# A graph attention layer on one core: adjacency through GpSimd's casting queue, all column blocks split in two f16 parts

### What does this kernel compute?

```
h   = relu(layernorm(x))                       # x: 8192 x 256, f32
Wh  = h @ W_w + W_b                            # 8192 x 256
e   = leaky_relu((Wh @ a1)[:, None] + (Wh @ a2)[None, :], 0.2)
att = softmax(where(adj > 0, e, -9e15), axis=1)  # adj: 8192 x 8192, int32, 0 or 1
out = x + att @ Wh
```

### What does the change do?

The adjacency transfers move from SyncE's queue to GpSimd's and have int32 as their source type and uint8 as their destination type; `cast` on ScalarE and the int32 buffer are gone, the byte buffer has 12 slots where it had 6, and the transposed buffer has two halves. The transfers of the first eight sets are issued between the additions that GpSimd makes in the projection. Every block is split in two f16 parts and `in_f32` is gone; since an edge is now the byte 1 and not 2^14 in fp8, the factor 2^14 goes into `high` and `low`. VectorE makes the masks of a unit one unit before its low part, and has one transpose behind each unit's low part.

```diff
-    NAT = 4
-    R8 = 6
+    R8 = 12
-        nat = sb("adj_rows", [P, NAT, SQ, 4 * QP * CW], I32)
-        rows8 = sb("adj_rows8", [P, R8, SQ, 4 * QP * CW], F8)
-        cols8 = sb("adj_cols8", [P, CW, R, 4], F8)
+        rows8 = sb("adj_rows8", [P, R8, SQ, 4 * QP * CW], U8)
+        cols8 = sb("adj_cols8", [P, 2, CW, R, 4], U8)
...
+            def load_adj(n):
+                if n >= R8:
+                    pool.wait_ge(s_T, n - R8 + 1)
+                s, k, m = n // NSET, n % NSET // SETS, n % SETS
+                for q in range(NQ):
+                    pool.dma_start(rows8[QP * q:QP * (q + 1), n % R8], adj_v[s, m, k, q]).then_inc(s_rows[n % R8], 16)
+
+            for b in range(NB):
+                add_wh(b, b % 2, b < 2)
+                if b >= SETS and b % 4 == 0 and b // 4 - 2 < SETS:
+                    load_adj(b // 4 - 2)
             pool.wait_ge(s_ext, 1)
             nc.gpsimd.partition_all_reduce(top[:, :], ext[:, :], P, RMAX).then_inc(s_top, 1)
+            for n in range(SETS, NSET * NS):
+                load_adj(n)
...
-                nc.scalar.activation(rows8[:, n % R8], nat[:, n % NAT], ACT.Relu, scale=EDGE, saturate=False).then_inc(s_cast, 1)
...
-                at, n = 2 * (i % RING), 1 if i % RING == LAST else 2
-                nc.scalar.copy(Et[:, at:at + n, 0, :], Wt[:, i % RING, 0:n, :]).then_inc(s_H, 1)
+                at = 2 * (i % RING)
+                nc.scalar.mul(Et[:, at:at + 2, 0, :], Wt[:, i % RING], SCALE).then_inc(s_H, 1)
...
             for g in range(NC * NS):
+                for i in range(NI):
+                    later, at = divmod(NI * g + i + RING, NI)
+                    after, turn = divmod(NI * g + i + 1, NI)
+                    if after < NC:
+                        x_high(NI * after + turn)
+                    if after < NC * NS:
+                        high(after, turn)
+                    if later < NC * NS:
+                        product(later, at)
...
-                dve.wait_ge(s_cast, n + 1)
-                if g:
-                    dve.wait_ge(s_M, NI * g)
+                dve.wait_ge(s_rows[n % R8], 16 * NQ * (n // R8 + 1))
+                if g > 1:
+                    dve.wait_ge(s_M, NI * (g - 1))
...
-                nc.vector.tensor_tensor(Et[:, at:at + n, 1, :], Wt[:, i % RING, 0:n, :], Et[:, at:at + n, 0, :],
-                                        ALU.subtract).then_inc(s_E, 1)
+                nc.vector.scalar_tensor_tensor(out=Et[:, at:at + 2, 1, :], in0=Wt[:, i % RING], scalar=SCALE,
+                                               in1=Et[:, at:at + 2, 0, :], op0=ALU.mult, op1=ALU.subtract).then_inc(s_E, 1)
...
+            weights(0, 0)
             for g in range(NC * NS):
+                start = g and g % NC == 0
+                for i in range(NI):
+                    if start and i == 2:
+                        finish(g // NC - 1, 0)
+                    if i + 1 < NI:
+                        weights(g, i + 1)
+                    elif g + 1 < NC * NS:
+                        weights(g + 1, 0)
+                    if start and i == 2:
+                        finish(g // NC - 1, 1)
+                    unit_low(g, i)
+                    if i < NI - 1:
+                        turn(g, i)
+                    if i == NI - 2:
+                        turn(g, i + 1)
...
             def unit(s, k, first):
-                if k % RING == LAST:
-                    ...
-                    for m in range(M):
-                        ins = in_f32(m, k)
-                    ins.then_inc(s_pn, 1)
                 pe.wait_ge(s_E, NK * s + (k + 1))
...
-                for e in range(1 if k % RING == LAST else 2):
+                for e in range(2):
                     for m in range(M):
                         for n in range(3):
                             ins = part(m, k, e, n)
```

### What did one profiled run look like?

One profiled execution on the slowest core, in us unless ns is written; L12 is line 12 of the kernel. 1 busy time (PEld: TensorE's weight loads), 2 busy tenths in 40 slices (PEclk: granted clock), 3 DMA queues, 4 the chain that ended last, 5 costly groups with the idle time before them and its releaser, 6 DMA issues.

```text
span 1668.4 us, 30392 instructions
## 1 busy us (share of the span) xinstructions
PE 1513.2 (91%) x12228; PEld 1300.3 (78%) x12228; DVE 1363.2 (82%) x1155; ACT 1492.5 (89%) x1223; POOL 44.0 (3%) x72
## 2 busy tenths in 40 slices
PE   3850998889999899989999899989999899989998
PEld 2740877778888788878888788878888788878887
DVE  4642889989888789897888788897888788888894
ACT  3665999999999799998999799989999799989992
POOL 0640000000000000000000000000000000000000
PEclk9985999999999999999999999999999999999999
DMA  9609998789999999989998899889999899989910
GB/s 193 125 1 195 195 214 170 162 175 200 224 203 190 197 204 202 195 183 200 206 192 189 177 224 203 181 195 197 209 190 191 177 214 197 202 174 204 208 23 26
DMA packets 170783, 300.61 MB, mean 180 GB/s; under 512 B 19472, under 2 KB 36496, under 8 KB 170640
## 3 DMA queue, kind: packets, MB, share of 16 engines
q1 hardware_dynamic: 170640, 298.55, 85.5%
HBM read 290.06 MB, written 8.42 MB: 179 GB/s over the span
## 4 chain that ended last, share of the span: by engine, by line
PE 71%; ACT 13%; DVE 6%; issue 5%; DMA 3%; SPq 1%; POOLq 0%; DVEq 0%; POOL 0%; ACTq 0%
PE acc L670 56%; PE acc L674 11%; ACT work L354 6%; ACT adj_rows L338 3%; PE acc L646 3%; ACT work L369 3%; DMA adj_rows<-in_adj 2%; DVE work L564 2%; DVE work L557 1%; ACT X L376 1%; DVE xr L585 1%; DMA work<-in_x 1%; PE acc L638 1%; SPq L212 1%; DVE xr L457 1%
## 5 line engine op out<-in xcount | busy, mean ns | idle before, releaser
L670 PE MATMUL acc<-X,work 128*128 128x257 f16 x10752 | 1233.5, 274 | 18.6 <-DVE work L564 18.6
L670 PEld LDWEIGHTS acc<-X,work 128*128 128x128 f16 x10752 | 1046.8, 97 | 192.4 <-DVE work L564 22.0
L557 DVE SCALAR_TENSOR_TENSOR work<-work,sigma,adj_cols 128x2048 f32<-128x2048 f32 x256 | 595.7, 2348 | 109.4 <-ACT work L354 106.1
L564 DVE TENSOR_TENSOR work<-work 128x2048 f16<-128x2048 f32 (+1 forms) x256 | 510.4, 2012 | 85.3 <-ACT work L369 85.3
L338 ACT ACTIVATE adj_rows<-adj_rows 128x2048 fp8e5<-128x2048 int32 x256 | 480.5, 1900 | 28.2 <-DMA adj_rows<-in_adj 28.2
L369 ACT CAST work<-work 128x2048 f16<-128x2048 f32 (+1 forms) x256 | 420.9, 1674 | 32.4 <-PE acc L670 29.8
L354 ACT ACTIVATE work<-q_odd,r_j 128x1024 f32<-128x1024 f32 x256 | 274.6, 1136 | 25.3 <-PE acc L674 19.3
L354 ACT ACTIVATE work<-work,r_j 128x1024 f32<-128x1024 f32 x256 | 274.4, 1135 | 14.9 <-PE acc L674 12.1
L674 PE MATMUL acc<-X,work 128*128 128x257 f32 x1024 | 241.9, 381 | 0.0
L674 PEld LDWEIGHTS acc<-X,work 128*128 128x128 f32 x1024 | 185.1, 190 | 22.8
L506 DVE STREAM_TRANSPOSE adj_cols<-adj_rows 128x512 int32<-128x512 int32 x256 | 163.2, 684 | 36.4 <-ACT adj_rows L338 33.1
(11 more groups left out here) (63 smaller groups left out, 106.7 us busy)
## 6 DMA issues: line engine op xcount, KB each, us to landing
adj_rows<-in_adj SPq DMA_DIRECT2D x1024, 256.0 KB, 7.5
work<-in_x SPq DMA_DIRECT2D x16, 512.0 KB, 22.3
xr<-in_x SPq DMA_DIRECT2D x16, 512.0 KB, 11.4
out<-xr SPq DMA_DIRECT2D x16, 512.0 KB, 4.2
work<-q_rows SPq DMA_DIRECT2D x4, 512.0 KB, 4.4
q_odd<-q_rows SPq DMA_DIRECT2D x4, 512.0 KB, 4.4
q_odd<-in_L_gnn_W_w SPq DMA_DIRECT2D x2, 128.0 KB, 2.1
xr<-in_L_gnn_a SPq DMA_DIRECT2D x2, 128.0 KB, 6.2
```

The source lines that it names most:

```text
L557: nc.vector.scalar_tensor_tensor(out=slot, in0=slot, scalar=sigma[:, 0:1], in1=edges, op0=ALU.max, op1=ALU.min).then_inc(s_M, 1)
L564: nc.vector.tensor_tensor(Et[:, at:at + n, 1, :], Wt[:, i % RING, 0:n, :], Et[:, at:at + n, 0, :], ALU.subtract).then_inc(s_E, 1)
L670: return nc.tensor.matmul(acc[:, m, 0:F1], Et[:, 2 * (k % RING) + e, 1 if n == 2 else 0, m * P:(m + 1) * P], X16[:, 2 * k + e, 1 if n == 1 ...
```

### What were the times without the change?

| | |
|---|---|
| median of 3 runs | 1670.63 us (1670.17 to 1675.16) |
| the profiled execution: time, span | 1670.3 us, 1668.4 us |
| busy share of the span: TensorE, VectorE, ScalarE, GpSimd | 91%, 82%, 89%, 3% |
| mean granted clock of TensorE, share of full speed | 0.966 |
| DMA queue issued by SyncE | 298.55 MB, 85.5% of 16 engines' span |
| chain that ended last, by engine | TensorE 71%, ScalarE 13%, VectorE 6%, issue 5%, DMA 3% |
| ScalarE: cast of a set, product of one block, high part of two blocks | 1.90, 1.14, 1.89 us |
| VectorE: reading four accumulators in `finish` (two such per super-row) | 0.18 + 1.66 us |
| VectorE and ScalarE in the first super-row: one block of X, low and high part | 0.45, 0.45 us |
| first matmul of the main loop | at 169.4 us |

### What happened to the run time?

Change in run time: -4.7%.

The changed kernel takes 1592.98 us (median of 4 runs, 1590.38 to 1594.4), against 1670.4 us for the kernel before (median of 4); the ratio is 0.953, with a 95% interval of 0.951 to 0.955: 77 us, or 4.7%, faster. Run again later, beside other kernels, it took 1594.29 us (ratio 0.954, 0.952 to 0.955). The profiled execution has a span of 1590.7 us.

The account below looks back on a forecast made before the run. The prediction took VectorE to bound the kernel by a hair: 133 us start plus 1,441 us of VectorE plus about 20 us at the end gives 1,594, with 1% small waits 1,610; it predicted 1,612 us, range 1,580 to 1,700.

Parts of the forecast that it names:

- Before, the main loop runs at TensorE's pace: Main loop of the kernel before: TensorE sets the pace, about 48 f16 matmuls at 0.110 us per unit of two column blocks.
- Splitting saves 45 us of TensorE: Main loop: splitting every block into f16 parts saves 64 x 8 x 0.11 = 45 us, bringing a TensorE unit to 5.3 us.
- the forecast's sum: VectorE's total: 1,382 us for units, 30 us reading accumulators, 29 us low parts of X, together 1,441 us.
- VectorE becomes the narrowest engine, 5.4 us a unit: Main loop: masks 2.35, low part about 2.35 and transpose 0.68 us make VectorE narrowest by a hair, 5.4 us a unit.
- an estimate for the low part: VectorE's low part per unit: about 2.35 us, from a subtraction of that size at 2.28, now with a multiplication.
- small waits: Whole kernel: an allowance of 1% on top of 1,594 us, giving 1,610 us.
- The masks start at about 133 us, held by the q row: Start: eight sets fetched during the projection let masks begin when the q row allows, about 133 us instead of 155.5.
- GpSimd's queue may bind: Adjacency transfers: descriptors or casting slow a set to 6.2 to 6.5 us, giving 1,695 us; slower overall had chance 0.29.

### Why was the prediction right, and where it was wrong?

The forecast was 1,612 us in a range of 1,580 to 1,700, with the better chance on faster; the kernel took 1593 us. The direction and the range held. Of the steps, some held and some missed, and the misses partly cancelled.

**The main cause.** The adjacency cast leaves ScalarE, and only then can TensorE's saving be had. Moving the cast into GpSimd's transfers, and nothing else, brought 47 us (1623.5 us). Splitting all blocks, and nothing else, cost 18 us (1689.1 us). Both together brought 79 us with the old order of work (1591.8 us), and 77 us with the new one. So the split is worth 32 us on top of the casting queue and less than nothing without it, for then ScalarE, with the cast and all the high parts, needs 5.7 us a unit where TensorE needs 5.3. What inside the queue's part belongs to the cast and what to the earlier loads was read from traces and not tried apart: 12 of its 47 us lie before the first matmul, 19 in the first super-row, where ScalarE had been busy for 168 of 170 us, and 16 in the rest.

**"Before, the main loop runs at TensorE's pace": half right.** Between the ends of super-rows it did, at 22.05 us for four units:

```profile
640.36 3.63 PE L674 MATMUL acc<-X,work 128*128 128x257 f32 x16
662.41 3.63 PE L674 MATMUL acc<-X,work 128*128 128x257 f32 x16
```

But ScalarE needed about the same, 1.80 us for the cast, 2.08 for the products and on average 1.59 for the high part, 5.5 us a unit from start to start. The forecast did not say that two engines were tied. The queue alone, which takes nothing from TensorE and leaves its 22.05 us as they were, still brought 16 us in seven super-rows. Most of that is at their openings: TensorE's idle time between the last matmul of one and the first of the next was 6.4 to 6.7 us at five of the last six openings before, and came down to 3.8 to 4.0. That it was ScalarE's load which made them long is a reading of these traces; it was not tried apart. These two lines of the profile, the opening matmuls of two neighbouring super-rows, are from the kernel before:

```profile
741.25 0.39 PE L685 MATMUL acc<-mean_wh,tiny 128*128 128x257 f16 x1 [6.40 <-DVE xr L585]
926.73 0.39 PE L685 MATMUL acc<-mean_wh,tiny 128*128 128x257 f16 x1 [6.68 <-DVE xr L585]
```

185.5 us lie between them; with the casting queue alone the distance was 182.9 us:

```profile
703.38 0.28 PE L657 MATMUL acc<-mean_wh,tiny 128*128 128x257 f16 x1 [3.83 <-issue]
886.30 0.39 PE L657 MATMUL acc<-mean_wh,tiny 128*128 128x257 f16 x1 [3.79 <-issue]
```

and in the changed kernel 178.0 us:

```profile
878.45 0.40 PE L605 MATMUL acc<-mean_wh,tiny 128*128 128x257 f16 x1 [3.79 <-issue]
1056.41 0.39 PE L605 MATMUL acc<-mean_wh,tiny 128*128 128x257 f16 x1 [4.32 <-DVE work L503]
```

**"Splitting saves 45 us of TensorE": the product is wrong, and the work is not the time.** Its own factors, 64 x 8 x 0.11, make 56 us; measured between the ends of super-rows, a unit fell from 5.51 to 5.31 us, 52 us over 256 units. The 45 us did not enter the forecast's sum, which went by VectorE. In the seven later super-rows the split on top of the queue brought 38 us. In the first super-row it cost 6 us: there VectorE has the low parts of X besides, was busy for 166 of 170 us with the casting queue alone already, and took 5.85 us a unit in the changed kernel.

**"VectorE becomes the narrowest engine, 5.4 us a unit": this is the step that failed.** It added up the durations of rows, with an estimate for the low part. The durations measured in the changed kernel (2.32, 2.28 and 0.70 us) add up to 5.30, 0.1 less. The larger part of the miss is that the next instruction starts before the duration of the one before it has run out: mask, low part and transpose start 2.23, 2.21 and 0.62 us apart, 5.06 us in all, less than TensorE's 5.31. With three quarters of each transpose left out from the third group on, 0.4 us of VectorE a unit, the seven later super-rows took 1243.0 us instead of 1241.5. So TensorE is the narrowest engine there: 32 x 5.31 = 170 us of the 175 to 178 us of a later super-row, and the rest is at its opening. The Trainium skill's Vector Engine (DVE) Microarchitecture Reference (5.2 Measured stream behaviour on trn2) has 1.0417 ns a column and about 75 ns an instruction after overlap; for 2,048 columns that is an estimate of 2.21 us, and the trace, with 2.21 to 2.23 us from start to start, agrees. Adding up durations made the main loop too long: from the first mask to the last low part the forecast had 1,441 us of VectorE and about 16 us of small waits, and the changed kernel took 1,427.

**"The masks start at about 133 us, held by the q row": missed by 9 us.** The q row is the row of factors of a super-row, stored to memory and read back into all partitions before ScalarE can make its products. The mechanism, eight sets fetched during the projection, held: the masks no longer wait for the adjacency. But GpSimd put 48 casting transfers into the DMA engines from 117 us on, just as the q row had to go out and come back, and the masks started at 141.6 us. With those transfers held until the q row had landed, the kernel took 1585.4 us against 1594.3 us beside it, and the two legs of the row 9.3 us instead of 20.2. This error made the start too short. Start and loop together leave 19 us between forecast and time: from 133 us on the forecast had 1,479 us, from 141.6 us on there were 1,451. That the forecast came this near owes something to luck, as one error hid a part of the other.

**"GpSimd's queue may bind": it did not.** A set costs GpSimd 4 x 0.54 = 2.2 us of a unit's 5.3, and it waited 796 us in all for free slots. The cost of the queue appeared only in that burst at the start.

### What carries over to other kernels?

When two engines share the pace, try the change that relieves the one in a version of its own and beside the change that relieves the other: here one alone is worth 47 us, the other alone costs 18, and together they bring 79. Compare engines by the distance from start to start in the timeline and not by the mean duration: here the durations of VectorE's three instructions add up to 5.30 us, level with TensorE's 5.31, and their starts to 5.06, clearly below it. And when loads move to a queue that runs far ahead, look for a small transfer on the critical path that they will overtake, and hold them until it is through.

### What did the runs show of the hardware?

- Transfers that cast int32 to bytes kept no engine waiting in the later super-rows: GpSimd issues one of 128 pieces of 2 KB in 0.54 us, and the sets, which the kernel fetches at one per 5.3 us or so, kept the DMA engines at 72 to 74% from 340 to 1400 us, where the uncast loads and the other traffic had them at 93 to 95%. How fast the queue could go at most was not measured; in the burst after 117 us, 48 issues took 25.9 us, 2.2 us a set.
- A small transfer pays for a burst of others: four stores of 8 KB each took 13.1 us with the burst and 5.8 us without, and the q row of 4 KB, read back into 128 partitions (512 KB in all), took 7.1 us against 3.5.
- The end of a super-row costs TensorE more than its idle time. Four stretches of the changed kernel around one, with the granted clock as the last figure but two:

```profile
870.00:874.70 4.70, 4.66 (x43) 3.83 (x40) 3.53 (x6) 0.00 (x0) 1.43 (x3) 1.00 0.93 92
874.70:878.40 3.70, 0.00 (x0) 0.00 (x0) 3.27 (x6) 3.37 (x3) 0.00 (x0) 0.83 0.61 186
878.40:883.90 5.50, 5.46 (x26) 3.85 (x27) 5.50 (x4) 4.50 (x4) 2.15 (x4) 0.50 0.98 251
883.90:891.00 7.10, 7.10 (x66) 6.19 (x65) 3.28 (x3) 0.00 (x0) 2.14 (x4) 1.00 0.84 64
```

  After 3.7 us without a matmul the clock stands at 0.50, which is 1.2 GHz, for the next 5.5 us: 26 matmuls at about 0.21 us, where the 66 behind them take 0.11 us each at 1.00, which is 2.4 GHz. So by an estimate from these numbers, 26 matmuls at 0.10 us more each, an idle time of 3.8 us costs about 6.4.
